# GpSimd waits for the normalisation of x1 before it takes up its next work

## The chip, the cores and the metric

One core of a Trainium2 chip runs the whole program. Times are microseconds on the device, from a run's start to its end; a profile is of one execution. PE is TensorE (PEld its weight loads), DVE is VectorE, ACT is ScalarE, POOL is GpSimd.

## The reference

Two layers of a gated cross-attention stack over 64 batches of 256 rows by 256 columns, each with a context of 120 rows:

```python
x = x + tanh(g_xattn[0]) * L0_xattn(layernorm(x), ctx_1024, ...)   # 16 heads of 64
x = x + tanh(g_ffn[0])   * L0_ffn(layernorm(x), ...)               # 8 experts, gated, all computed
x = x + tanh(g_xattn[1]) * L1_xattn(layernorm(x), ctx_1024, ...)   # 16 heads of 16
x = x + tanh(g_ffn[1])   * L1_ffn(layernorm(x), ...)               # 8 experts, 512 rows only
```

The layernorm is (x - mean) / sqrt(var + 1e-5) over the 256 columns, without scale or shift. Every product on the main path is made in float32, or from parts: a value is split into `hi` (rounded) and `lo` (value minus hi), and three products are added.

## The kernel before

Batches run through a software pipeline. A step has a letter for its stage: `n` (normalise x, keys, queries, values and row maxima of the first attention, for the next batch), `x` (scores, softmax and output of the first attention), `p` (normalise its result, called x1, gate of the first FFN), `y` (FFN, second attention, for the batch before), `z` (its output). The last FFN (`m`) comes at the end. `ORDER` lists the steps of one turn; `run` (L396) gives each engine those steps of the list that it has a function for, in this one order. So an engine's queue is fixed, and engines meet only by semaphores. `ENDS` holds the orders of the first and last turns, `Fori(3, B - 1)` runs the turns between.

x1 is normalised twice in a batch. VectorE makes its mean and variance (`statistics`); GpSimd makes 1/std with two small instructions (`rstd`, L539: an add, then a power, each waiting for the one before); VectorE makes `xn` = (x1 - mean) * (1/std) in two instructions, one for each 128 rows (`normalise`, L1175), and counts `y_normed` up by one. TensorE transposes `xn`, four transposes into one PSUM bank (`transposes`, L832, instructions at L838).

- First, behind the first attention: GpSimd's `y_norm2` is its step `p_stat`, VectorE's normalisation is the step `p_norm`, TensorE's transposes are `p_tr2`.
- Then, behind the FFN, whose result is again x1: GpSimd's `y_stat3`, VectorE's `y_norm3`, TensorE's `y_tr3`.

What stands on the queues around the first of them: GpSimd `p_stat`, `n_q` 0, `n_k` 1, `n_q` 1, `n_q` 2, `n_q` 3, `n_res`; VectorE `p_stat`, `n_k` 1, `p_norm`, `p_tr2`, then the row maxima; ScalarE `n_q` 0, `n_k` 1, `n_q` 1, `n_q` 2, `p_tr2`, `n_q` 3, then the exponentials; TensorE `n_k` 1, `n_q` 1, `n_q` 2, `p_tr2`, `n_q` 3, `n_max` 0, `y_st` 0, `n_max` 1. A step `n_q` c goes through three engines: ScalarE copies the queries from a PSUM bank twice, rounded into `q_hi` (L663) and whole into `q_full` (L695); GpSimd makes `q_lo` = `q_full` - `q_hi` (L592). `q_full` has two halves, used in turn: ScalarE's copy of c waits until GpSimd has made `q_lo` of c - 2. That copy also frees the PSUM bank. `n_k` 1 on GpSimd makes `kmx` (L585) from the keys; TensorE's row maxima (`n_max`, L887) need `kmx`, the `q_hi`, and two free banks.

Around the second: GpSimd `y_stat3`, `x_hi` 0 to `x_hi` 3; VectorE `y_stat3`, `x_mul` 0, `x_mul` 1, `y_norm3`, `x_mul` 2, `x_mul` 3, `y_tr3`. `x_mul` g (L1220) scales a quarter of the attention's result into one of two halves of `an`; ScalarE makes `q_hi` of it (L790), GpSimd `q_lo` (L597, in `x_lo`); `x_mul` 2 and 3 wait until GpSimd has made `q_lo` of 0 and 1. `y_tr3` on VectorE makes `yT_lo` (L1207) from the transposes' bank and frees it; TensorE's queries of the second attention (`y_q`, L818) wait for that.

Four PSUM banks (`Ring`, `g` in the rows) are filled by the steps in `FILLS` in their order, each waiting until the bank's last content has been read. Two lines of the code set the waits that the prediction follows:

```python
                x_qlo.wait(act, i, c - 1)                                # ScalarE, before q_full of c
                ...
                    x_attn_lo.wait(dve, i, g - 1)                        # VectorE, x_mul of g, if g >= 2
```

Of the kernel before, what the change touches and what calls it, by code (L numbers as in the profile page):

```python
# [246 lines left out]
def flamingo_stack(nc, x, ctx, gates, wq, wk, wv, wo, bo, gate_b, ew, eb, w1, w1k, w1v, bqkv1, bo1,  # L247
                   router_idx, router_w, gu, gu_b, dn, dn_b, out):
    es = ExitStack()
    with es:  # L250
# [9 lines left out]
        def signal(name, per=1):  # L260
            return Signal(sem(name), per)
# [17 lines left out]
        def w1o_s(n):  # L279
# [76 lines left out]
        y_stats, y_rs, y_resd, y_normed = (signal("y_stats", 4), signal("y_rs", 4), signal("y_resd"),  # L356
                                           signal("y_normed", 2))
# [92 lines left out]
        def _(sp):  # L450
# [26 lines left out]
            def y_out(i, _):  # L477
                y_made.wait(sp, i, 1)
                sp.dma_start(out_rows[i], y_x3[:]).then_inc(y_stored.sem, 16)

            def m_load(i, _):
                for job in (X_K[1], X_V[1]):
                    ring.full(sp, B - 1, job)
                sp.wait_ge(y_stored.sem, 16 * (B - 3))
                for b in range(NTOK // S):
                    sp.dma_start(xm[:, b * T:(b + 1) * T, :], out_rows[b]).then_inc(m_in, 16)
                for e in range(2):
                    m_gate_weights(i, e)

            def m_dn_bias(i, _):  # L490
                sp.wait_ge(m_zeroed, 2)
                sp.dma_start(dn_b_s[0:NE, :], dn_b).then_inc(dn_b_in, 16)
# [27 lines left out]
        def _(pool):  # L520
# [18 lines left out]
            def rstd(mv, rs, stats, k_stats, done, k, i):  # L539

                stats.wait(pool, i, k_stats)
                g.tensor_tensor(rs[:, 0, :], mv[:, :, 1], eps[:], ALU.add).then_inc(done.sem, 1)  # L542
                done.wait(pool, i, k + 1)
                g.tensor_tensor(rs[:, 1, :], rs[:, 0, :], neg_half[:, 0:T], ALU.pow).then_inc(done.sem, 1)  # L544
# [11 lines left out]

            def y_norm2(i, _):
                rstd(y_mv, y_rstd, y_stats, 2, y_rs, 0, i)

            def y_stat3(i, _):  # L560
                rstd(y_mv, y_rstd, y_stats, 4, y_rs, 2, i)

            def y_res(i, _):

                if first(i):
                    pool.wait_ge(eb_done, 1)
                y_stored.wait(pool, i, 0)
                g.tensor_tensor(y_x3[:], x1[:], bo1_tg[:].unsqueeze(1).broadcast_to([P, T, D]),
                                ALU.add).then_inc(y_resd.sem, 1)
# [54 lines left out]
            def ones1():  # L624
                pool.wait_ge(split_lo, NSPLIT)
                g.memset(vx1[:], 1.0).then_inc(vx1_ones, 1)

            run(pool, {"n_stat": n_norm, "n_res": n_res, "p_stat": y_norm2, "y_stat3": y_stat3, "y_res": y_res, "y_k": y_k,
                       "n_k": x_k, "n_q": x_q, "x_hi": x_lo, "m_zero": m_zero, "m_stat": m_stat, "m_sig": m_glu_up}, None, {AFTER_X[3]: ones1})

# [837 lines left out]
```

## Time and profile before

| | |
|---|---|
| Time, median of 3 runs | 3775.74 us (3772.87 to 3776.51) |
| Profiled execution, its own time | 3774.71 us |
| its span, first to last instruction | 3772.6 us |
| mean granted TensorE clock | 0.996 of full speed |
| busy: PE, PEld, DVE, ACT, POOL | 97%, 79%, 70%, 45%, 37% |
| DMA | 64.83 MB, 17 GB/s mean |

Busy is the share of the span in which an engine had an instruction; matmuls overlap, so PE at 97% is not PE at its peak. From the third batch to the last but one the turns look alike.

### The profile page before, as it was taken

The page shows a single profiled execution, that of the slowest core. Times are in us where ns is not written, and L with a number is a line of the kernel's source. Part 1 is how long each engine was busy: PE and PEld are TensorE (multiplying, and loading weights), DVE is VectorE, ACT ScalarE, POOL GpSimd, SP SyncE. Part 2 cuts the span into 40 slices and gives each one's busy share as a digit, 9 for nine tenths or more (in the row PEclk, how much of TensorE's full clock was granted, in tenths as well). Part 3 has the DMA queues.
Part 4 walks back from the last instruction along what each step waited for, and adds up shares of the span by engine and source line. Part 5 has one row for each costly group of instructions (what it writes and reads, how often), then busy time and mean ns, then how long its engine had stood idle before and what let it go on. Part 6 is the DMA issues. An engine that isn't in the chain of part 4 may idle for free.

```text
span 3772.6 us, 95482 instructions
## 1 busy us (share of the span) xinstructions
PE 3665.2 (97%) x34836; PEld 2991.3 (79%) x34836; DVE 2636.4 (70%) x5694; ACT 1711.5 (45%) x3115; POOL 1386.7 (37%) x1333
## 2 busy tenths in 40 slices
PE   7999999999999999999999999999999999999998
PEld 5778878878878878878878878878878878878865
DVE  4676776776776776776776776776776776776775
ACT  4444444444444444444444444444444444444431
POOL 3333433433433433433433433433433433433323
PEclk9999999999999999999999999999999999999999
DMA  3000000000000000000000000000000000000001
GB/s 96 11 14 16 12 12 16 12 12 16 12 12 16 12 12 16 12 13 16 12 13 16 11 13 16 12 13 16 12 13 16 11 13 16 11 13 16 11 26 65
DMA packets 58916, 64.83 MB, mean 17 GB/s; under 512 B 5344, under 2 KB 55808, under 8 KB 58240
## 3 DMA queue, kind: packets, MB, share of 16 engines
q10 hardware_dynamic: 34688, 32.52, 2.8%
q1 hardware_dynamic: 24192, 31.81, 2.6%
q8 instruction: 25, 0.41, 0.0%
q14 instruction: 11, 0.09, 0.0%
HBM read 47.01 MB, written 17.30 MB: 17 GB/s over the span
## 4 chain that ended last, share of the span: by engine, by line
PE 91%; DVE 6%; ACT 1%; issue 1%; POOL 0%; SPq 0%; DMA 0%; DVEq 0%; ACTq 0%; POOLq 0%
PE g L818 28%; PE g L824 17%; PE scores L818 12%; PE scores L921 6%; PE g L971 6%; DVE xn L1177 4%; PE g L887 4%; PE g L990 3%; PE scores L955 3%; PE scores L981 3%; PE g L838 3%; PE scores L925 2%; PE g L898 1%; DVE kT_lo L1207 1%; ACT kT_hi L663 1%
## 5 line engine op out<-in xcount | busy, mean ns | idle before, releaser
L761 ACT ACTIVATE prob<-scores 120x1024 f32<-120x1024 f32 x512 | 498.5, 1023 | 509.0 <-PE scores L925 438.4
L1316 DVE SCALAR_TENSOR_TENSOR x<-g,lg_w,x 128x256 f32<-128x256 f32 x1024 | 494.8, 483 | 250.3 <-PE g L818 226.7
L597 POOL TENSOR_TENSOR q_lo<-an,q_hi 128x512 fp32r<-128x512 f32 x256 | 331.7, 1308 | 278.0 <-ACT q_hi L790 278.0
L818 PE MATMUL g<-ew_hi,yT_hi 128*128 128x512 f32 x1024 | 426.5, 416 | 0.0
L818 PE MATMUL g<-ew_lo,yT_hi 128*128 128x512 f32 x1024 | 401.7, 392 | 0.0
L818 PE MATMUL g<-ew_hi,yT_lo 128*128 128x512 f32 x1024 | 399.5, 390 | 0.0
L1255 DVE TENSOR_REDUCE y_nm<-g 128x4 f32<-128x480 f32 x512 | 301.0, 650 | 110.6 <-PE g L898 110.6
L542 POOL TENSOR_TENSOR y_rstd<-y_mv,eps 128x2 f32<-128x2 f32 x128 | 25.0, 195 | 960.7 <-DVE y_mv L1172 960.7
L1255 DVE TENSOR_REDUCE x_nm<-g 128x4 f32<-128x480 f32 x512 | 313.1, 654 | 82.6 <-PE g L887 82.6
L592 POOL TENSOR_TENSOR q_lo<-q_full,q_hi 128x512 fp32r<-128x512 f32 x256 | 330.3, 1299 | 65.3 <-ACT q_full L695 65.3
L542 POOL TENSOR_TENSOR x_rstd<-x_mv,eps 128x2 f32<-128x2 f32 x64 | 12.5, 195 | 886.1 <-DVE x_mv L1172 886.1
L818 PE MATMUL g<-xT_hi,wq_hi 128*128 128x256 f32 x1024 | 308.7, 301 | 4.9 <-ACT q_full L695 4.9
L818 PE MATMUL scores<-wo_hi,q_hi 128*128 128x256 f32 x1024 | 306.7, 300 | 0.0
L818 PE MATMUL scores<-wo_lo,q_hi 128*128 128x256 f32 x1024 | 288.0, 281 | 0.0
L818 PE MATMUL g<-xT_hi,wq_lo 128*128 128x256 f32 x1024 | 287.8, 281 | 0.0
L818 PE MATMUL scores<-wo_hi,q_lo 128*128 128x256 f32 x1024 | 287.3, 281 | 0.0
L818 PE MATMUL g<-xT_lo,wq_hi 128*128 128x256 f32 x1024 | 287.1, 280 | 0.0
L1177 DVE TENSOR_SCALAR xn<-x,y_mv,y_rstd 128x256 f32<-128x256 f32 x256 | 253.5, 1032 | 2.7 <-POOL y_rstd L544 2.7
L824 PE MATMUL g<-ctxT,wk_s 128*128 128x120 f32 x2048 | 250.5, 276 | 0.1
L971 PE MATMUL g<-prob,vx 120*32 120x256 f32 x4096 | 244.9, 379 | 0.4 <-ACT ctxT L670 0.4
L663 ACT CAST q_hi<-g 128x512 fp32r<-128x512 f32 x256 | 149.9, 586 | 206.5 <-PE g L818 206.5
L824 PEld LDWEIGHTS g<-ctxT,wk_s 128*128 128x128 f32 x2048 | 241.5, 193 | 0.8 <-issue 0.4
(213 smaller groups left out, 9540.8 us busy)
## 6 DMA issues: line engine op xcount, KB each, us to landing
x_in<-in_x ACTq DMA_DIRECT2D x64, 256.0 KB, 2.8
out<-y_x SPq DMA_DIRECT2D x64, 256.0 KB, 2.1
ctx_in<-in_ctx ACTq DMA_DIRECT2D x128, 120.0 KB, 2.3
wk_s<-in_gu SPq DMA_DIRECT2D x8, 512.0 KB, 3.4
vx<-in_ew SPq DMA_DIRECT2D x2, 1024.0 KB, 5.0
wk_s<-in_wk SPq DMA_DIRECT2D x1, 1024.0 KB, 5.2
prob<-in_wq SPq DMA_DIRECT2D x1, 1024.0 KB, 7.7
wv_s<-in_wv SPq DMA_DIRECT2D x1, 1024.0 KB, 10.4
```

Source lines behind the costliest of these rows:

```text
L592: g.tensor_tensor(flat(q[1][:, 2 * c:2 * c + 2, :]), q_full[:, c % 2, :], flat(q[0][:, 2 * c:2 * c + 2, :]).bitcast(F32), ALU.subtract).th ...
L597: g.tensor_tensor(q[1][:, 2 * h:2 * h + 2, :], an[:, 2 * (h % 2):2 * (h % 2) + 2, :], q[0][:, 2 * h:2 * h + 2, :].bitcast(F32), ALU.subtra ...
L663: a.copy(dst, ring.bank(job)[:, 0:cols]).then_inc(done.sem, 1)
L761: a.activation(prob[:, e].rearrange("p o u s -> p (o u s)"), scores[0:NK, banks, :].rearrange("p o c -> p (o c)"), ACT.Exp, scale=scale).t ...
L818: ins = t_.matmul(out_, lhsT[u], rhs[v], start=first and n == 1, stop=last and n == 3 * len(terms))
L824: ins = t_.matmul(out_, lhsT, rhs, start=n == 0, stop=n == len(terms) - 1)
L887: ins = t_.matmul(ring.bank(job)[:, u % 2 * 2 * NK:(u % 2 + 1) * 2 * NK], q[0][:, 4 * c + u, t * P:(t + 1) * P], flat(kmx[:, 4 * c + u]), ...
L921: t_.matmul(banks[0:NK, o, cols], keys(rows, p)[a], queries(rows, p)[b], start=a + b == 0, stop=False)
L971: ins = t_.matmul(ring.bank(X_PV[g])[32 * j:32 * j + 32, a * S:(a + 1) * S], vx[0:NK, col:col + 32], prob[:, g, j % 2, j // 2, :], start=T ...
L1177: ins = v.tensor_scalar(dst[:, t, :], src[:, t, :], mv[:, t, 0:1], rs[:, 1, t:t + 1], ALU.subtract, ALU.mult)
L1255: ring.has_emptied(v.tensor_reduce(heads, ring.bank(job[1])[:, 0:4 * NK].rearrange("p (h n) -> p h n", h=4), AX_X, ALU.max, negate=True), ...
L1316: ins = v.scalar_tensor_tensor(out=x1[:, t, :], in0=ring.bank(Y_FFN[j])[:, o * D:(o + 1) * D], scalar=lg_w[:, t, 2 * n + o:2 * n + o + 1], ...
```

## The change

Behind each of the two calls of `rstd` for x1, GpSimd waits until VectorE has counted `y_normed` for that normalisation, and so until both `xn` instructions have ended. `y_normed` counts two per batch. What follows on GpSimd's queue, in both places a `q_lo`, starts after that. The call for x (`n_norm`) is left as it was, and no other engine's program is touched.

```diff
             def y_norm2(i, _):
                 rstd(y_mv, y_rstd, y_stats, 2, y_rs, 0, i)
+                y_normed.wait(pool, i, 1)
 
             def y_stat3(i, _):
                 rstd(y_mv, y_rstd, y_stats, 4, y_rs, 2, i)
+                y_normed.wait(pool, i, 2)
```

## Rows read from the trace of the kernel before

**Rows 1.** The page's chain that ended last, by line, with shares of the span.

```profile
PE g L818 28%; PE g L824 17%; PE scores L818 12%; PE scores L921 6%; PE g L971 6%; DVE xn L1177 4%; PE g L887 4%; PE g L990 3%; PE scores L955 3%; PE scores L981 3%; PE g L838 3%; PE scores L925 2%; PE g L898 1%; DVE kT_lo L1207 1%; ACT kT_hi L663 1%
```

**Rows 2.** Tile `xn`: durations in ns (min/median/max); who waited, us in all, times.

```profile
L1177 DVE TENSOR_SCALAR xn<-x,y_mv,y_rstd x256: 401/519/1874, 69.6 to 3671.1; 128x256 f32<-128x256 f32 x128
...
  PE g L838: 47.5, 64
```

**Rows 3.** Timeline at `p_norm`: start us, duration us, instruction, [idle before <-who ended it].

```profile
1826.41 0.52 DVE L1177 TENSOR_SCALAR xn<-x,y_mv,y_rstd 128x256 f32<-128x256 f32 x1
1826.85 1.87 DVE L1177 TENSOR_SCALAR xn<-x,y_mv,y_rstd 128x256 f32<-128x256 f32 x1
...
1825.49 1.29 POOL L592 TENSOR_TENSOR q_lo<-q_full,q_hi 128x512 fp32r<-128x512 f32 x1
1826.74 1.83 POOL L585 TENSOR_TENSOR kmx<-kT_hi,half 128x960 fp32r<-128x960 f32 x1
1828.54 1.31 POOL L592 TENSOR_TENSOR q_lo<-q_full,q_hi 128x512 fp32r<-128x512 f32 x1
...
1828.65 0.59 ACT L695 COPY q_full<-g 128x512 f32<-128x512 f32 x1
1831.44 0.59 ACT L695 COPY q_full<-g 128x512 f32<-128x512 f32 x1
...
1828.86 0.33 PE L838 MATMUL g<-ident,xn 128*128 128x128 f32 x1 [0.72 <-DVE xn L1177]
...
1832.43 0.38 PE L887 MATMUL g<-kmx,q_hi 128*128 128x240 f32 x1
```

**Rows 4.** Timeline of the same turn at `y_norm3`.

```profile
1806.81 1.70 DVE L1177 TENSOR_SCALAR xn<-x,y_mv,y_rstd 128x256 f32<-128x256 f32 x2
1809.16 1.29 DVE L1220 TENSOR_TENSOR an<-g,inv 128x512 f32<-128x512 f32 x2 [0.65 <-ACT inv L780]
...
1807.03 2.62 POOL L597 TENSOR_TENSOR q_lo<-an,q_hi 128x512 fp32r<-128x512 f32 x2 [0.56 <-ACT q_hi L790]
...
1811.55 0.36 PE L818 MATMUL g<-yT_hi,w_hi 128*128 128x256 f32 x1
```

**Rows 5.** Timeline: the pair at `y_norm3`, first and last of 61 alike.

```profile
165.54 1.70 DVE L1177 TENSOR_SCALAR xn<-x,y_mv,y_rstd 128x256 f32<-128x256 f32 x2
...
3561.31 1.70 DVE L1177 TENSOR_SCALAR xn<-x,y_mv,y_rstd 128x256 f32<-128x256 f32 x2
```

**Rows 6.** Timeline of batch 1 at its `y_norm3`.

```profile
104.84 0.70 POOL L544 TENSOR_TENSOR y_rstd<-y_rstd,neg_half 128x2 f32<-128x2 f32 x1
107.63 2.53 POOL L597 TENSOR_TENSOR q_lo<-an,q_hi 128x512 fp32r<-128x512 f32 x2 [2.10 <-ACT q_hi L790]
...
105.57 0.74 DVE L1177 TENSOR_SCALAR xn<-x,y_mv,y_rstd 128x256 f32<-128x256 f32 x2 [0.51 <-POOL y_rstd L544]
110.29 0.69 DVE L1220 TENSOR_TENSOR an<-g,inv 128x512 f32<-128x512 f32 x1 [0.20 <-POOL q_lo L597]
...
111.73 0.36 PE L818 MATMUL g<-yT_hi,w_hi 128*128 128x256 f32 x1 [0.47 <-DVE yT_lo L1207]
```

**Rows 7.** Timelines of hand-overs: VectorE to GpSimd twice, ScalarE to TensorE.

```profile
1824.21 0.25 DVE L1172 BATCH_NORM_AGGREGATE y_mv<-y_st 128x2 f32<-128x6 f32 x2
1824.54 0.19 POOL L542 TENSOR_TENSOR y_rstd<-y_mv,eps 128x2 f32<-128x2 f32 x1 [5.59 <-DVE y_mv L1172]
...
92.38 0.59 DVE L1241 SCALAR_TENSOR_TENSOR k_lo<-g,bqkv_s,k_hi 128x120 fp32r<-128x120 f32 x2 [0.43 <-ACT k_hi L703]
93.12 0.99 POOL L576 TENSOR_TENSOR kbd_hi<-k_hi,own_row 128x480 fp32r<-128x480 f32 x1 [2.19 <-DVE k_lo L1241]
...
33.43 0.59 ACT L695 COPY q_full<-g 128x512 f32<-128x512 f32 x1
34.30 0.68 PE L887 MATMUL g<-kmx,q_hi 128*128 128x240 f32 x4 [0.95 <-ACT q_full L695]
```

**Rows 8.** Timeline: a `kmx` with no `xn` beside it, and the next start.

```profile
1815.91 1.79 POOL L585 TENSOR_TENSOR kmx<-kT_hi,half 128x960 fp32r<-128x960 f32 x1
1817.66 1.29 POOL L568 TENSOR_TENSOR y_x<-x,bo_tg 128x512 f32<-128x512 f32 x1
```

## The prediction

> **What bounds the kernel now.** I read the chain of waits by line first: it is TensorE almost everywhere, and the one entry of another engine that weighs is `xn`, VectorE's normalisation, with 4% of the span [rows 1]. Next the view of the tile `xn`: TensorE waited for it 64 times, 47.5 us in all, and one instruction of the x1 form took anything from 401 to 1874 ns [rows 2]. That is one wait per batch, of 0.72 us in the middle of the run [rows 3], at the first of the two normalisations of x1 (`p_norm`). Then the timelines of one batch at the two places where x1 is normalised. At both, GpSimd has just made 1/std and goes straight on, and VectorE's `xn` runs beside it. At `p_norm` the second `xn` lasts 1.87 us and ends at 1828.72, just behind the end of GpSimd's `kmx` at 1828.57 [rows 3]; at `y_norm3` the pair lasts 1.70 us [rows 4], the same in the first and the last of 61 batches [rows 5]. In batch 1, where GpSimd was idle, the same pair took 0.74 us [rows 6]. So an `xn` is held while GpSimd runs, and the change takes that away: 2.31 to 0.74 us at one place, 1.70 to 0.74 at the other. The question is what GpSimd's lateness costs.
>
> **What a wait on GpSimd costs.** A single wait of GpSimd on VectorE: `y_mv` ends at 1824.46, GpSimd starts at 1824.54, 0.08 us. With a second wait in front of the same instruction it is 92.97 to 93.12, 0.15 us [rows 7]. After the change the first `q_lo` has two waits, its own and the new one. I take 0.15 and keep 0.08 as the other end.
>
> **Part 1, behind `p_norm` (62 of 64 batches; the first and the last have an order of their own).** `xn` starts at 1826.41 as before, since what it waits for is untouched, and ends at 1826.41 + 0.74 = 1827.15 instead of 1828.72. TensorE's transposes of it come when its queue reaches them, so the 0.72 us of idle time go. Now GpSimd's queue, which had been `q_lo`(0) at 1825.49, `kmx` at 1826.74 and `q_lo`(1) at 1828.54. The new start of `q_lo`(0) is 1827.15 + 0.15 = 1827.30. From the start of a `q_lo` to that of the `kmx` behind it is 1.25 us [rows 3]; from a `kmx` without VectorE to the next start 1.75 [rows 8]; a `q_lo` takes 1.29. So `q_lo`(1) starts at 1830.30 and ends at 1831.59.
>
> Who waits for that: ScalarE's third and fourth `q_full` write the buffers that `q_lo`(0) and `q_lo`(1) read. The third started at 1828.65 [rows 3]; `q_lo`(0) now ends at 1828.59, so it just isn't touched. The fourth started at 1831.44; it must now wait for 1831.59. For the way from GpSimd to ScalarE no row exists; GpSimd to VectorE is 0.03 (105.54 to 105.57) for a single wait and 0.13 (110.16 to 110.29) for one of several [rows 6]. `q_full` has a single wait of this kind, so I take 0.04: start 1831.63, end 1832.22. That copy empties the PSUM bank that TensorE's second group of maxima (`n_max` 1, L887) fills. In the first batch that very pair is in the trace as a wait: `q_full` ends at 34.02, L887 starts at 34.30, 0.28 later, as more waits follow [rows 7]. So L887 starts at 1832.22 + 0.28 = 1832.50. Before, it started at 1832.43 [rows 3]. The 0.72 us won at the transposes are all given back four steps later, and 0.07 us more: 62 x 0.07 = 4.3 us lost. With a wait of 0.08 on GpSimd it is 0.00; with 0.13 for GpSimd to ScalarE as well as the 0.15, 62 x 0.16 = 9.9 us lost. The shortest that TensorE might take after `q_full` is what it takes after `xn` with two waits, 1828.72 to 1828.86 [rows 3], 0.14: then 62 x 0.07 = 4.3 us are won, or 62 x 0.14 = 8.7 with the 0.08 on GpSimd as well. I stay with 0.28, since it is the same two instructions.
>
> **Part 2, behind `y_norm3` (61 batches).** `xn` ends at 1806.81 + 0.74 = 1807.55 instead of 1808.51. Nobody was waiting for the 0.96 us: TensorE's waits for `xn` are one per batch [rows 2], and that one is spent in part 1. But `q_lo`(0) starts at 1807.55 + 0.15 = 1807.70 instead of 1807.03. Two in a row without VectorE take 2.53 us [rows 6], so `q_lo`(1) ends at 1810.23 instead of 1809.65 (1807.03 + 2.62). The third `x_mul`, at 1809.16 [rows 4], needs `q_lo`(0), done at 1808.96: no delay. The fourth needs `q_lo`(1). From there the whole sequel stands in batch 1, where `x_mul` waited for GpSimd: `q_lo`(1) ended at 110.16, `x_mul`, then `yT_lo`, and TensorE started the queries (`y_q`, L818) at 111.73 with 0.47 us of idle time put down to `yT_lo` [rows 6]: 1.57 us. So `y_q` starts at 1810.23 + 1.57 = 1811.80. Before, it started at 1811.55 [rows 4], without idle time. 61 x 0.25 = 15.3 us lost; with 0.08 for the wait 61 x 0.18 = 11.0; with a pair as long as beside `xn`, 2.62, 61 x 0.34 = 20.7.
>
> The Trainium skill (page "SBUF — State Buffer", section "Who interferes with whom") has a rule that speaks against this change: VectorE and GpSimd share a port pair as an exclusive lock, and whichever starts first isn't slowed, only the other stands still. By it GpSimd gains nothing from being alone and only starts later, and part 2 comes out at its upper end. The trace agrees with the standing still of VectorE (1.87 us for 0.40) but not quite with the rest: 2.62 us beside `xn`, 2.53 alone.
>
> **First and last batch.** Of the 47.5 us of waiting, 62 x 0.72 = 44.6 lie in part 1; the other 2.9 are the most that the two batches with other orders can give back. I take half, 1.5 us won.
>
> **Sum.** The profiled execution took 3774.71 us, 1.03 below the median of the runs. 4.3 + 15.3 - 1.5 = 18.1 us more: 3792.8 on its scale, 3793.8 on that of the median. I say 3793.
>
> **Rivals.**
> (a) The gain stays (faster). TensorE keeps the 0.72 us at `p_norm`: 44.6 + 1.5 won, against 15.3 lost in part 2: 3745 us. For it speaks the chain, which credits `xn` with 4%. It needs `q_lo`(1) to end by 1830.8, 0.8 us before what GpSimd's own durations allow; it decides as soon as L887 doesn't wait for the fourth `q_full`. If part 2 cost nothing as well, 3730. Chance 0.09.
> (b) No change. The hand-overs are at their short ends: 0.08 on GpSimd, 0.14 from `q_full` to L887. Part 1 wins 8.7 us, part 2 loses 11.0, 1.5 won at the ends: 0.8 won, 3775 us, and some 4 us to either side. Against it: the 0.28 was seen on the very same pair. Chance 0.13.
> (c) Worse: 0.13 from GpSimd to ScalarE and a `q_lo` pair of 2.62 us: 9.9 + 20.7 - 1.5 = 29 us more, 3805. Or `q_lo`(0) misses the third `q_full` as well (it has 0.06 us to spare), and ScalarE's queue slides behind it. Chance 0.1.
> (d) The change doesn't do what it says: `xn` stays at 2.31 us because it was held by something else. Then GpSimd starts 1.57 us later still and `n_max` 1 with it, 62 x 1.64 = 102 us from part 1 alone. Against it: 0.74 us in batch 1 with GpSimd idle. Chance 0.02.
>
> **How the numbers follow.** About 0.2% (7.5 us) is what a measurement of this kernel can tell from no change. My own case, 9.5 (0.0 + 11.0 - 1.5) to 23.7 us more (9.9 + 15.3 - 1.5), 3785 to 3800, has 0.66; with (c) and (d) slower has 0.78. No change has (b)'s 0.13, faster has (a)'s 0.09. The range reaches down into (b) and up to (c): 3774 to 3803.
>
> **What would show it.** In the profile after, all x1 `xn` at 0.40 us; TensorE's wait for `xn` at L838 all but gone; new waits in its place, ScalarE `q_full` (L695) for GpSimd `q_lo` (L592), TensorE L887 for `q_full`, some 0.9 us 62 times, VectorE `an` (L1220) for GpSimd `q_lo` (L597) and TensorE L818 for `yT_lo`, some 0.2 to 0.3 us 61 times. A period between batches of about 56.9 us instead of 56.60 ((3561.31 - 165.54) / 60) [rows 5]. I am wrong if L887 starts without waiting (then (a)), or if `y_q` starts without idle time.

## The result, and the profile after

The changed kernel takes 3766.41 us (median of 20 runs, 3762.31 to 3771.06) against 3773.91 us before in the same series (3767.89 to 3778.20): 0.998 of the time, 95% interval 0.9973 to 0.9987, some 7.5 us faster: small, but clear of the noise. The forecast was 3793 us, 18 us slower. Its direction was wrong.

In the page's chain by line, `xn` has 1% left of its 4%; GpSimd's `q_lo`, with 2%, and `kmx`, with 1%, have come in (against [rows 1]):

```profile
PE g L820 26%; PE g L826 17%; PE scores L820 13%; PE scores L923 6%; PE g L973 6%; PE g L992 3%; PE scores L983 3%; PE g L889 3%; POOL q_lo L594 2%; PE g L840 2%; PE scores L927 2%; PE scores L957 2%; PE g L900 1%; POOL kmx L587 1%; DVE xn L1179 1%
```

The tile `xn` (durations in ns, min/median/max; lines below the change are two higher) answers to [rows 2]. Every one of the 256 now takes what it takes alone, and TensorE's waits for it, 47.5 us before, are down to one of 0.2 us and two of its weight loads:

```profile
L1179 DVE TENSOR_SCALAR xn<-x,y_mv,y_rstd x256: 403/407/414, 69.0 to 3660.9; 128x256 f32<-128x256 f32 x128
...
  PEld g L840: 3.3, 2
  PE g L840: 0.2, 1
```

The view of the waits (who waited for whom, us in all, times, longest us) shows what came in their place:

```profile
POOL q_lo L594 <- DVE xn L1179: 111.3, 63, 1.8
ACT q_full L697 <- POOL q_lo L594: 61.5, 63, 1.0
PE g L889 <- ACT q_full L697: 41.2, 62, 0.9
DVE an L1222 <- POOL q_lo L599: 26.3, 63, 0.5
PEld g L820 <- DVE yT_lo L1209: 12.5, 60, 0.2
```

So all new waits that were forecast are there, though L889 waits 0.66 us on average (41.2 / 62) where 0.9 had been forecast. The timeline at `p_norm`, one turn (answers to [rows 3]):

```profile
1820.86 0.73 DVE L1179 TENSOR_SCALAR xn<-x,y_mv,y_rstd 128x256 f32<-128x256 f32 x2
...
1821.75 1.29 POOL L594 TENSOR_TENSOR q_lo<-q_full,q_hi 128x512 fp32r<-128x512 f32 x1 [1.79 <-DVE xn L1179]
1823.00 1.79 POOL L587 TENSOR_TENSOR kmx<-kT_hi,half 128x960 fp32r<-128x960 f32 x1
1824.75 3.77 POOL L594 TENSOR_TENSOR q_lo<-q_full,q_hi 128x512 fp32r<-128x512 f32 x3
...
1826.07 0.58 ACT L697 COPY q_full<-g 128x512 f32<-128x512 f32 x1 [0.99 <-POOL q_lo L594]
...
1822.45 0.60 PE L840 MATMUL g<-ident,xn 128*128 128x128 f32 x4
1826.71 0.50 PE L889 MATMUL g<-kmx,q_hi 128*128 128x240 f32 x2 [0.67 <-ACT q_full L697]
```

The transposes (L840) start without idle time, and L889 starts 0.05 us after the end of `q_full` (1826.65 to 1826.71), not 0.28. From the start of `xn` to L889 it is 5.85 us; it was 6.02 [rows 3], and 6.09 were forecast. At `y_norm3` (answers to [rows 4]):

```profile
1801.16 0.73 DVE L1179 TENSOR_SCALAR xn<-x,y_mv,y_rstd 128x256 f32<-128x256 f32 x2
1804.63 0.69 DVE L1222 TENSOR_TENSOR an<-g,inv 128x512 f32<-128x512 f32 x1 [0.43 <-POOL q_lo L599]
1805.24 0.68 DVE L1209 TENSOR_TENSOR yT_lo<-g,yT_hi 128x512 fp32r<-128x512 f32 x1
...
1802.06 2.54 POOL L599 TENSOR_TENSOR q_lo<-an,q_hi 128x512 fp32r<-128x512 f32 x2 [1.24 <-ACT q_hi L792]
...
1805.98 0.38 PE L820 MATMUL g<-yT_hi,w_hi 128*128 128x256 f32 x1
```

`q_lo`(1) ends at 1804.60, `an` starts at 1804.63 (0.03 later, where 0.13 had been taken), `yT_lo` ends at 1805.92, `y_q` starts at 1805.98 (0.06, where 0.15 had been taken). From `xn` to `y_q` it is 4.82 us; it was 4.74 [rows 4], and 4.99 were forecast.

One turn lasts 56.50 us instead of 56.60; 56.9 were forecast. Compared instruction by instruction (medians of 25 turns), TensorE's own starts in one turn of the loop give: 0.87 us won at L840 behind `p_norm`, 0.05 in the matmuls behind it, 0.73 lost at L889; 0.15 won at L840 behind `y_norm3`, 0.22 lost at `y_q`; the other steps lose 0.02. Together 0.10 us are won in each turn, some 6 of the 7.5 us; the rest lies outside the loop.

### The profile page after: what moved, and what is told of

Same layout as the page of the kernel before. It is cut to its first block, busy times and chain, and to the rows that moved or that the text cites. A ratio compares the mean times of both kernels' runs of the same rounds, so it can differ in the third digit from the quotient of the medians.

```text
span 3761.4 us, 95610 instructions
## 1 busy us (share of the span) xinstructions
PE 3660.9 (97%) x34836; PEld 2987.7 (79%) x34836; DVE 2476.0 (66%) x5694; ACT 1708.0 (45%) x3115; POOL 1371.8 (36%) x1333
## 4 chain that ended last, share of the span: by engine, by line
PE 85%; issue 4%; POOL 4%; DVE 3%; ACT 3%; SPq 0%; DMA 0%; POOLq 0%; DVEq 0%; ACTq 0%
PE g L820 26%; PE g L826 17%; PE scores L820 13%; PE scores L923 6%; PE g L973 6%; PE g L992 3%; PE scores L983 3%; PE g L889 3%; POOL q_lo L594 2%; PE g L840 2%; PE scores L927 2%; PE scores L957 2%; PE g L900 1%; POOL kmx L587 1%; DVE xn L1179 1%
## 5 line engine op out<-in xcount | busy, mean ns | idle before, releaser
L1222 DVE TENSOR_TENSOR an<-g,inv 128x512 f32<-128x512 f32 x256 | 171.1, 690 | 140.7 <-ACT inv L782 113.9
L826 PE MATMUL g<-wv_s,ctxT 128*120 128x512 f32 x512 | 240.3, 592 | 1.1 <-DVE lg_w L1280 1.1
```

Of the source, the lines that this page charges most:

```text
L826: ins = t_.matmul(out_, lhsT, rhs, start=n == 0, stop=n == len(terms) - 1)
L1222: ring.has_emptied(v.tensor_tensor(an[:, 2 * (g % 2):2 * (g % 2) + 2, :], ring.bank(X_PV[g])[:].rearrange("p (a s) -> p a s", a=2), inv[:, ...
```

## The experiments

The theory after the comparison: the gain of the first wait (0.18 us in a turn) is what is left of 0.87 us, the rest being given back at L889 because `q_lo`(1) comes too late for the fourth `q_full`; the second wait loses 0.08; and my hand-overs were wrong because they were read in turns that are written out in front of the loop.

**The first wait alone.**

```diff
             def y_norm2(i, _):
                 rstd(y_mv, y_rstd, y_stats, 2, y_rs, 0, i)
+                y_normed.wait(pool, i, 1)
```

> Only the wait behind p_norm is added. Theory (the gain lies here: 0.87 us won at the transposes L838, 0.69 given back at n_max 1, so 0.18 us per batch): 62 x 0.18 = 11 us faster than before, about 3763 us. Rival (the gain lies in the second wait or in the first and last batches): no change, within 4 us of before, 3770 to 3778.

Measured: 3757.62 us against 3772.47 of before beside it, ratio 0.9963 (0.995 to 0.9977): 14.9 us faster, twice what both waits bring. TensorE's starts within a turn show the 0.87 and 0.05 won and 0.74 lost again, and nothing else of 0.03 us or more; the turn lasts 56.42 us, 0.18 less than before. The theory holds; the rival (no change) is out. 0.18 us in a turn make 11 of the 14.9 us; the other 4 lie outside the loop, and no run followed them up.

**The second wait alone.**

```diff
             def y_stat3(i, _):
                 rstd(y_mv, y_rstd, y_stats, 4, y_rs, 2, i)
+                y_normed.wait(pool, i, 2)
```

> Only the wait behind y_norm3 is added. Theory (TensorE wins 0.15 us at the transposes of y_tr3 and loses 0.23 at y_q): 61 x 0.08 = 5 us slower than before, and up to 3 us more in the turns outside the loop, 3776 to 3781 us. Rival (it is this wait that makes the changed kernel faster than before): 3760 to 3769 us.

Measured: 3777.2 us against 3771.48, ratio 1.0013 (1.0004 to 1.0022): 5.7 us slower. The turn lasts 56.70 us, 0.10 more; TensorE's starts show 0.15 won at the transposes and 0.23 lost at `y_q`. So the second half of the change works against the first, as the forecast had it, at under half of the forecast's price (0.25 us a turn).

**The first wait, moved behind the first `q_lo`.** `q_lo`(0) was at work before `xn` could start anyway [rows 3]; only `kmx` and what follows are held back.

```diff
             def x_q(i, c):
                 ...
                                 flat(q[0][:, 2 * c:2 * c + 2, :]).bitcast(F32), ALU.subtract).then_inc(x_qlo.sem, 1)
+                if c == 0:
+                    y_normed.wait(pool, i, -1)
```

> Only the wait behind p_norm, and moved behind GpSimd's first q_lo: q_lo(0) runs while xn still waits for kT_lo, the wait then holds kmx back. Theory (the 0.87 us are given back only because q_lo(1) comes too late for the fourth q_full): the first xn is held to about 0.52 us, the second takes 0.4, kmx starts about 1.1 us earlier than in the changed kernel, q_lo(1) ends about when the fourth q_full would start anyway, and the 0.87 us stay: 62 x 0.87 = 54 us faster than before, about 3720 us. Rival (another wait further down takes the gain back, whatever GpSimd does): 3755 to 3770 us.

Measured: 3715.89 us against 3772.47, ratio 0.9849 (0.9836 to 0.9863): 56.6 us faster than before, and the best of all the versions. Its timeline at `p_norm`:

```profile
1795.95 0.85 DVE L1179 TENSOR_SCALAR xn<-x,y_mv,y_rstd 128x256 f32<-128x256 f32 x2
...
1795.03 1.29 POOL L592 TENSOR_TENSOR q_lo<-q_full,q_hi 128x512 fp32r<-128x512 f32 x1
1796.88 1.79 POOL L585 TENSOR_TENSOR kmx<-kT_hi,half 128x960 fp32r<-128x960 f32 x1 [0.55 <-DVE xn L1179]
1798.62 3.80 POOL L592 TENSOR_TENSOR q_lo<-q_full,q_hi 128x512 fp32r<-128x512 f32 x3
...
1800.07 0.59 ACT L697 COPY q_full<-g 128x512 f32<-128x512 f32 x1
...
1797.55 0.60 PE L840 MATMUL g<-ident,xn 128*128 128x128 f32 x4
1801.07 0.72 PE L889 MATMUL g<-kmx,q_hi 128*128 128x240 f32 x4
```

`xn` loses 0.12 us to the `q_lo` that is still at work; `q_lo`(1) ends in time, the fourth `q_full` and L889 wait for nobody, and TensorE's chain stands at 97% of the span. The turn lasts 55.70 us, 0.90 less than before: the 0.87 and 0.05 stay. The rival, that something else would take them back, is out.

**The changed kernel with a third place for `q_full`.**

```diff
+        def q_slot(c):
+            return flat(an[:, 2:4, :]) if c == 2 else q_full[:, c % 3 % 2, :]
...
-                x_qlo.wait(act, i, c - 1)
-                ring.has_emptied(a.copy(q_full[:, c % 2, :], ring.bank(X_Q[c])[:, 0:2 * S]), X_Q[c])
+                if c == 2:
+                    x_attn_lo.wait(act, i, 0)
+                else:
+                    x_qlo.wait(act, i, (0, -2, None, 1)[c])
+                ring.has_emptied(a.copy(q_slot(c), ring.bank(X_Q[c])[:, 0:2 * S]), X_Q[c])
```

> The changed kernel, with a third place for q_full (in a half of an that is free then), so that the fourth copy waits for q_lo(0) instead of q_lo(1). Theory: the wait of q_full for q_lo and that of L887 for q_full vanish, 62 x 0.69 = 43 us faster than the changed kernel, about 3723 us. Rival (n_max 1 then waits for kmx or for another bank, or the loss comes from another place): within 8 us of the changed kernel, 3760 to 3772 us.

Measured: 3720.89 us against 3772.47, ratio 0.9864 (0.9849 to 0.9879): 51.6 us faster than before, and 45 faster than the next experiment in the same series, which ran like the changed kernel (3765.79). GpSimd and ScalarE here:

```profile
1799.37 1.29 POOL L597 TENSOR_TENSOR q_lo<-q_full,q_hi 128x512 fp32r<-128x512 f32 x1 [1.79 <-DVE xn L1185]
1802.36 1.29 POOL L597 TENSOR_TENSOR q_lo<-q_full,q_hi 128x512 fp32r<-128x512 f32 x1
...
1802.60 0.59 ACT L703 COPY q_full<-g 128x512 f32<-128x512 f32 x1
...
1803.59 0.72 PE L895 MATMUL g<-kmx,q_hi 128*128 128x240 f32 x4
```

GpSimd is as late as in the changed kernel, but `q_full` starts while `q_lo`(1) is still at work, and the matmuls of the maxima (L895 here) have no idle time before them. The 0.73 us lost there are gone, while the 0.22 lost at `y_q` stay. So at `p_norm` it was that one buffer, and nothing else, through which the lateness of GpSimd reached TensorE.

**Three waits more in front of `n_max` 1.**

```diff
                 ring.to_fill(pe, i, X_MAX[2 * n:2 * n + 2], *X_Q[2 * c:2 * c + 2])
+                if n == 1:
+                    x_normed.wait(pe, i, 1)
+                    x_khi.wait(pe, i, 2)
+                    x_kmx.wait(pe, i, c + 1)
```

> The changed kernel, with three waits more in front of TensorE's n_max 1, behind the wait for the banks; all three have long been met. Theory (a hand-over costs 0.05 us if the late wait is the last in the queue, and some 0.08 more for each wait behind it, which is how 0.28 came about in the first batch): L887 starts 0.23 us later after q_full, 62 x 0.23 = 14 us slower than the changed kernel, about 3781 us. Rival (waits that are met cost nothing, and the 0.28 had another cause): no change, 3762 to 3770 us.

Measured: 3765.79 us, the changed kernel's time. This looks like the rival, but the trace shows that in the loop the three waits did not come to stand behind the late one, as they should have. The wait for the bank is still the last there:

```profile
1825.12 0.59 ACT L697 COPY q_full<-g 128x512 f32<-128x512 f32 x1 [0.98 <-POOL q_lo L594]
...
1825.76 0.49 PE L893 MATMUL g<-kmx,q_hi 128*128 128x240 f32 x2 [0.66 <-ACT q_full L697]
```

L893 starts 0.05 us behind `q_full` (1825.71). The order of the waits in the code is not the order in the queue, and three more in the code made only 64 instructions more in the trace, one for each batch. What the loop shows is that waits that stand in front of the late one cost nothing; on waits behind it, it says nothing.

The turns written out in front of the loop say more. There, with the three added waits, the late one stands fourth in the queue instead of first, with three met waits behind it as in the changed kernel. In the turn that makes batch 3 ready:

```profile
185.50 0.59 ACT L697 COPY q_full<-g 128x512 f32<-128x512 f32 x1 [0.90 <-POOL q_lo L594]
...
186.29 0.35 PE L893 MATMUL g<-kmx,q_hi 128*128 128x240 f32 x1 [0.73 <-issue]
```

L893 starts 0.20 us behind `q_full` (186.09); in the changed kernel the same matmul, in the same turn, starts 0.26 behind it. With as many waits behind the late one, a fixed price for each would have given 0.26 again. So the price changes with the order in one and the same turn; how it is made up stays open.

**Four turns of the loop written out.**

```diff
+            for i in range(3, 7):
+                one(i, i - 1, i + 1, i, i - 2)
-            with eng.Fori(3, B - 1) as i:
+            with eng.Fori(7, B - 1) as i:
                 one(i, i - 1, i + 1, i, i - 2)
```

> The changed kernel, with turns 3 to 6 written out in front of the loop, as turns 0 to 2 are; nothing else differs. Theory (in written-out turns the queue meets the late wait first and the met ones behind it, in the loop the late one last, so the hand-overs I took from such turns hold there only): in turns 3 to 6 L889 starts 0.26 us after q_full, an 0.13 after q_lo, y_q 0.15 after yT_lo, and from turn 7 on 0.05, 0.03 and 0.06. Rival (the first turns differ because of their own order or the loads beside them): turns 3 to 6 look like the loop, 0.05, 0.03 and 0.06.

The one execution took 3766.36 us. The last turn written out, ScalarE then TensorE:

```profile
413.11 0.58 ACT L699 COPY q_full<-g 128x512 f32<-128x512 f32 x1 [0.90 <-POOL q_lo L596]
...
413.95 0.35 PE L891 MATMUL g<-kmx,q_hi 128*128 128x240 f32 x1 [0.78 <-ACT q_full L699]
```

and the first turn of the loop:

```profile
469.76 0.59 ACT L699 COPY q_full<-g 128x512 f32<-128x512 f32 x1 [0.99 <-POOL q_lo L596]
...
470.40 0.38 PE L891 MATMUL g<-kmx,q_hi 128*128 128x240 f32 x1 [0.66 <-ACT q_full L699]
```

The end of `q_full` to L891: 413.69 to 413.95, 0.26 us, against 470.35 to 470.40, 0.05. At the other place, the same for `an` behind `q_lo` and `y_q` behind `yT_lo`, again the last turn written out and the first of the loop (GpSimd, then VectorE, then TensorE):

```profile
388.95 2.54 POOL L601 TENSOR_TENSOR q_lo<-an,q_hi 128x512 fp32r<-128x512 f32 x2 [1.13 <-ACT q_hi L794]
...
391.62 0.69 DVE L1224 TENSOR_TENSOR an<-g,inv 128x512 f32<-128x512 f32 x1 [0.55 <-POOL q_lo L601]
392.22 0.68 DVE L1211 TENSOR_TENSOR yT_lo<-g,yT_hi 128x512 fp32r<-128x512 f32 x1
...
393.05 0.35 PE L822 MATMUL g<-yT_hi,w_hi 128*128 128x256 f32 x1 [0.16 <-DVE yT_lo L1211]
...
445.76 2.54 POOL L601 TENSOR_TENSOR q_lo<-an,q_hi 128x512 fp32r<-128x512 f32 x2 [1.23 <-ACT q_hi L794]
...
448.33 0.69 DVE L1224 TENSOR_TENSOR an<-g,inv 128x512 f32<-128x512 f32 x1 [0.42 <-POOL q_lo L601]
448.94 0.68 DVE L1211 TENSOR_TENSOR yT_lo<-g,yT_hi 128x512 fp32r<-128x512 f32 x1
...
449.68 0.38 PE L822 MATMUL g<-yT_hi,w_hi 128*128 128x256 f32 x1
```

0.13 and 0.15 us in the turn written out (391.49 to 391.62, 392.90 to 393.05), 0.03 and 0.06 in the loop (448.30 to 448.33, 449.62 to 449.68). All four turns written out are like the first, all that follow like the second. The same work, in the same order, on the same instructions: the hand-overs differ by how the turn is written, and the rival (the first turns differ through their place in the run) is out. The trace also gives the semaphores in the order of the queue: for L891 the bank of `q_full` stands first of four in a turn written out, with three met waits behind it, and last in the loop, alone on the instruction; for `an`, GpSimd's semaphore is first of three in the one and last in the other. Between the end of `q_full` and L891, in the turn written out, the trace has two semaphore instructions, 0.11 us apart; in the loop it has none. That the order is what costs is read from these lists, and the turns written out in the previous experiment agree; no run changed the order in the loop.

## Why the prediction was wrong

- What bounds the kernel, and what the change takes away: right. `xn` is held while GpSimd works; 0.73 us for the pair at both places, as taken from batch 1 [rows 6].
- The wait on GpSimd: right. 0.16 us (1821.59 to 1821.75) and 0.17 (1801.89 to 1802.06), 0.15 taken. That price, too, came from a turn written out ([rows 7], at 93 us); it held: in both the late wait has one wait behind it.
- GpSimd's queue behind it: right to a few hundredths. `kmx` 1.25 us behind `q_lo`(0), `q_lo`(1) 1.75 behind `kmx`, the pair 2.54. The third `q_full` was not touched, the fourth was, 0.03 us after `q_lo`(1).
- The way back to TensorE: the mechanism was right, and the runs with the moved wait and with the third buffer show that it is the only one. The size was not. "In the first batch that very pair is in the trace as a wait: ... 0.28 later" was the step that failed: it is 0.05 in the loop. 62 x 0.23 = 14.3 us.
- The sequel to `y_q`: the same fault. "From there the whole sequel stands in batch 1" gave 1.57 us, in the loop it is 1.38 (1804.60 to 1805.98). 61 x 0.19 = 11.6 us. So the second wait costs 0.06 us a turn by the corrected sum, and 0.08 to 0.10 as measured alone.
- What TensorE lost to `xn`: sized too small, though the sum doesn't hang on it. At `p_norm` 0.92 us a turn were to be won, not 0.72, as the runs with one wait show; the idle time of a view falls short of it. At `y_norm3`, "Nobody was waiting for the 0.96 us" was not right: the transposes started at 1808.64, 0.13 us behind the end of `xn` [rows 4], and the second wait alone wins 0.15 there. `y_q` takes it back.
- Together 25.9 us too many: 18.1 less 25.9 is 7.8 us faster, and 7.5 were measured. That it comes so close is in part luck, as the 1.5 us for the first and last batch were a guess that no run tested. The forecast's rows were from the right instructions, but from a turn that is not in the loop. Shorter prices were in the rows: GpSimd to VectorE at 0.03 [rows 6], which I had used only for a single wait, and from the loop itself TensorE's 0.14 behind `xn` [rows 3], which I had set aside because the other pair was "the same two instructions".
- Of the rivals, (b) was nearest, but by a wait of 0.08 on GpSimd that isn't there. Its sum has a slip: 8.7 + 1.5 won and 11.0 lost are 0.8 us lost, not won, so 3776.5 us and not 3775. (a) describes what the moved wait and the third buffer do: 3716 and 3721 us. (d) is out: every `xn` takes 0.40 or 0.41 us.
- The port rule of the Trainium skill ("SBUF — State Buffer", "Who interferes with whom") agrees with `xn` standing still beside GpSimd (1.87 us for 0.40). It put part 2 at its upper end, 20.7 us lost; the second wait alone lost 5.7. GpSimd's pair, 2.62 us beside `xn`, is 2.54 now, so it did lose a little too; but there the first `xn` had started before it (1806.81 against 1807.03 [rows 4]), so this doesn't speak against the rule's first come, first served.

## What to carry to other kernels

A stall that is taken from one engine by holding another back is worth what the held engine's next customers leave of it: find the first buffer that the late engine frees, and hold only the work that collides (here: one instruction later, and the first wait is worth 56.6 us instead of 14.9). Price a hand-over from a turn of the loop that it will stand in, with the late wait at the same place among the others; a turn written out in front of the loop can have the waits of one instruction in another order. And try each half of a change alone: here the two halves had opposite signs.

## What was not expected of the hardware

A late wait that is the last of those in front of an instruction costs 0.03 us on VectorE (`an` behind `q_lo`) and 0.05 on TensorE (L889 behind `q_full`). With met waits behind it, it was 0.13 on VectorE (two behind) and 0.26 on TensorE (three behind). It isn't a fixed price for each wait: with three waits in front of the late one and three behind it, TensorE took 0.20. In the loop, met waits in front of the late one added nothing that the runs could show. And the order of the waits in the queue is not that of the code: the same step had its late wait first in the turns written out and last in the loop.
